# Reordering transposes, weight jobs and two pieces of work in a fused attention and FP4 feed-forward block

## The diff under test

The two last transposes of h of a tile (`hidden_transposes_b`) are split off and put behind the first piece of the next tile's gate/up, but for tile 5, whose transposes stay together, and the last two tiles. The weight jobs (up, first half of the channels, 512 columns) and (up, second half, 192 columns) trade slots 8 and 9. On ScalarE the relu and exponential of q1 go ahead of the copy of the numerators. The first piece of gate/up 1 goes ahead of the output product of tile 14.

```diff
 WEIGHT_JOBS_IN = {4: [("gu", 0, 0, 0)], 5: [("gu", 0, 1, 0), ("gu", 0, 0, 1)], 6: [("gu", 0, 1, 1)], 7: [("gu", 1, 0, 0)],
-                  8: [("gu", 1, 1, 0)], 9: [("gu", 1, 0, 1), ("gu", 1, 1, 1)], 11: [("wd", 0)], 13: [("wd", 1)], 14: [("wd", 2)]}
+                  8: [("gu", 1, 0, 1)], 9: [("gu", 1, 1, 0), ("gu", 1, 1, 1)], 11: [("wd", 0)], 13: [("wd", 1)], 14: [("wd", 2)]}
...
+                if "q0" in jobs:
+                    negative(g, 1)
+                    exponential(g, 1)
                 if is_own(s - 1) and s < TILES and not norm_first:
                     numerators_copied(s - 1)
...
                 if "q0" in jobs:
-                    for j in (1, 2, 3):
+                    for j in (2, 3):
                         negative(g, j)
                         exponential(g, j)
...
             def hidden_transposes(T):
+                hidden_transposes_a(T)
+                hidden_transposes_b(T)
+
+            def hidden_transposes_a(T):
                 p = T % 2
                 if T == 0:
                     pe.wait_ge(F["pad"], 1)
-                    for bank in (3, 4):
-                        take(bank, None)
+                    take(3, None)
                 pe.wait_ge(F["hq"], made(T, 0))
...
                 last.then_inc(F["hTa"], 1)
+
+            def hidden_transposes_b(T):
+                p = T % 2
+                if T == 0:
+                    take(4, None)
                 pe.wait_ge(F["hq"], made(T))
...
                     numerators(TILES - 1)
+                    gate_up(1, (0,))
                     output_product(TILES - 2)
-                    gate_up(1, (0, 1))
+                    gate_up(1, (1,))
                     numerators_by_token(TILES - 1)
...
                     gate_up(2, (1, 2))
-                    hidden_transposes(0)
+                    hidden_transposes_a(0)
...
                 else:
-                    gate_up(T, (0, 1))
+                    gate_up(T, (0,))
+                    hidden_transposes_b(T - 3)
+                    gate_up(T, (1,))
                     if T - 3 in REST_ON_TENSOR:
                         hidden_rest(T - 3)
                     gate_up(T, (2,))
...
-                    hidden_transposes(T - 2)
+                    hidden_transposes_a(T - 2)
+                    if T == OWN - 1:
+                        hidden_transposes_b(T - 2)
```

## The computation

```python
h = _layernorm(x) * (1 + ca) + sa                 # ca, sa, ga, ... from silu(c) @ wmod; ga, gb kept away from 0
x = x + ga * attention(h)
h = _layernorm(x) * (1 + cb) + sb
x = x + gb * ffn(h)

# attention: 16 heads of 16, phi = elu + 1
kv_prefix = jnp.cumsum(jnp.einsum('bhnd,bhne->bhnde', k, v), axis=2)
k_prefix = jnp.cumsum(k, axis=2)
out = einsum(q, kv_prefix) / (einsum(q, k_prefix) + 1e-6);  merged @ Wo.T + bo

# ffn: 256 -> 704 -> 256; fp4 = blocks of 16, scaled by max/6, rounded to 0 .5 1 1.5 2 3 4 6, scaled back
gate, y = fp4(h) @ fp4(w_gate).T, fp4(h) @ fp4(w_up).T
return fp4(silu(gate) * y) @ fp4(w_down).T
```

## Baseline

| what | value |
|---|---|
| time, median of 3 (lowest to highest) | 186.76 us (186.66 to 187.11) |
| the profiled execution: time / span of the slowest core | 186.44 us / 184.6 us |
| spans of the eight cores | 180.7 to 184.6 us |
| granted TensorE clock, mean of a core | 0.981 to 1.0 |
| busy: TensorE / VectorE / GpSimd / ScalarE | 92% / 77% / 59% / 56% |
| chain that ended last: TensorE / VectorE / issue / GpSimd / ScalarE | 44% / 18% / 12% / 12% / 9% |

### Its profile

How to read it: one execution, slowest core, us unless ns; L and a number is a source line. 1 busy time by engine, 2 the same in 40 slices (tenths; PEclk the granted TensorE clock), 3 DMA queues, 4 the chain that set the end, 5 groups by cost and what they waited for, 6 DMA issues and landing times.

```text
span 184.6 us, 3450 instructions; the slowest of 8 cores (180.7 to 184.6 us)
## 1 busy us (share of the span) xinstructions
PE 169.3 (92%) x1204; PEld 129.2 (70%) x1204; DVE 142.3 (77%) x320; ACT 103.2 (56%) x205; POOL 109.5 (59%) x139
## 2 busy tenths in 40 slices
PE   3869898999899997899999999999999999999994
PEld 3857354563369673468877778786879788888983
DVE  1277889875977897358587889899798999966982
ACT  2204797968896964927276853663446355344340
POOL 3268457189818782532437869769658867444550
PEclk9996999999999999999999999999999999999999
DMA  4899980000000000000000000000000000000012
GB/s 103 246 327 288 297 276 20 2 0 0 2 0 4 0 0 4 0 0 4 2 0 5 0 4 0 0 4 0 0 0 28 5 28 0 32 2 28 0 50 67
DMA packets 6677, 8.43 MB, mean 46 GB/s; under 512 B 514, under 2 KB 5506, under 8 KB 6660
## 3 DMA queue, kind: packets, MB, share of 16 engines
q1 hardware_dynamic: 6512, 8.19, 14.5%
q10 hardware_dynamic: 148, 0.01, 0.1%
HBM read 7.16 MB, written 1.05 MB: 44 GB/s over the span
## 4 chain that ended last, share of the span: by engine, by line
PE 44%; DVE 18%; issue 12%; POOL 12%; ACT 9%; DMA 3%; ACTq 0%; POOLq 0%; DVEq 0%
PE banks L1184 12%; PE banks L1256 6%; PE banks L1094 4%; DMA brow<-kv_bias 3%; PE banks L1022 2%; PE banks L1042 2%; PE banks L1004 2%; PE banks L995 2%; POOL qv L404 2%; PE banks L1101 2%; POOL guL L427 2%; PE banks L1056 2%; POOL raw_gu L420 2%; POOL rstd L398 2%; PE banks L1051 2%
## 5 line engine op out<-in xcount | busy, mean ns | idle before, releaser
L1184 PE MATMUL banks<-guH,f_xqTH 128*128 128x512 f32 (+1 forms) x48 | 19.3, 402 | 0.5 <-DVE f_ha L1573 0.3
L454 POOL TENSOR_SCALAR_AFFINE_SELECT sT<-sT 128x1024 f32<-128x1024 f32 x8 | 8.8, 1094 | 17.7 <-ACT sT L793 17.6
L1184 PE MATMUL banks<-guL,f_xqTH 128*128 128x512 f32 (+1 forms) x48 | 18.0, 375 | 0.0
L964 PE MATMUL banks<-wqkv,hT 128*128 128x512 f32 x32 | 15.7, 612 | 0.9 <-ACT banks L661 0.9
L509 POOL TENSOR_TENSOR f_hv<-f_h,f_hr 128x704 f32<-128x704 f32 (+2 forms) x10 | 12.1, 1213 | 7.3 <-DVE f_hr L1593 7.1
L995 PE MATMUL banks<-hT,wqkv 128*128 128x512 f32 x32 | 14.9, 602 | 1.4 <-ACT gu_whole L629 1.4
L499 POOL TENSOR_TENSOR f_ha<-f_ha,f_hnsc 128x704 f32<-128x704 f32 (+2 forms) x10 | 11.5, 1149 | 7.3 <-DVE f_ha L1573 6.9
L1184 PE MATMUL banks<-guH,f_xqTL 128*128 128x512 f32 (+1 forms) x48 | 13.8, 376 | 0.0
L1256 PE MATMUL banks<-wdH,hqTH 128*128 128x256 f32 x48 | 12.6, 292 | 0.1
L1256 PE MATMUL banks<-wdL,hqTH 128*128 128x256 f32 x48 | 12.1, 282 | 0.0
L1428 DVE SCALAR_TENSOR_TENSOR phiT<-banks,bqk,ex 128x512 f32<-128x512 f32 x8 | 5.9, 748 | 8.0 <-ACT ex L684 8.0
(11 more groups left out here) (181 smaller groups left out, 505.9 us busy)
## 6 DMA issues: line engine op xcount, KB each, us to landing
phiT<-x_first SPq DMA_DIRECT2D x2, 512.0 KB, 9.1
X<-x_own SPq DMA_DIRECT2D x2, 512.0 KB, 10.1
wmod_sb<-wmod SPq DMA_DIRECT2D x1, 1024.0 KB, 11.8
out<-X SPq DMA_DIRECT2D x8, 128.0 KB, 1.7
raw_d<-w_down SPq DMA_DIRECT2D x1, 704.0 KB, 11.2
raw_gu<-w_gate SPq DMA_DIRECT2D x1, 640.0 KB, 8.7
raw_gu<-w_up SPq DMA_DIRECT2D x1, 640.0 KB, 10.7
wmod_sb<-wmod SPq DMA_DIRECT2D x1, 512.0 KB, 8.7
```

The source lines that it names most:

```text
L454: nc.gpsimd.affine_select(out=b, in_=b, compare_op=ALU.is_ge, fill=0.0, base=0, pattern=[[0, HPC], [1, P]], channel_multiplier=-1).then_in ...
L964: last = nc.tensor.matmul(b, hT[:, g % 2, kc, tok], wqkv[:, kc, D:3 * D], start=(kc == 0 and t < BIAS_FROM), stop=(kc == DC - 1 and t >= B ...
L1184: last = nc.tensor.matmul(banks[:, base + piece, 0:w], x[:, T // 2 % 2, kc, p, :], g[:, kc, lo:lo + w], start=(n == 0), stop=(n == len(pro ...
```

## Timing with the edit

New time over old: 0.9848, so faster.

The changed kernel takes 184.35 us (median of 6, 182.93 to 184.81) against 187.02 us for the kernel before (median of 6 beside it): ratio 0.9848, 95% interval 0.9802 to 0.9893, so 2.7 us by the medians and faster, clear of the noise. The profiled execution took 184.73 us.

The account below looks back on a forecast made before the run. TensorE, busy for 92% of the span, was taken to set the pace. 186.8 - 1.3 (slot 10) - 0.4 (q1's relu) - 0.4 (feed-forward) = 184.7 us; predicted 184.6 us, range 183.4 to 186.2.

Parts of the forecast that it names:

- Main cause: Slot 10, attention: q0 waits 1.35 us for a PSUM bank because two narrow weight jobs share scratch columns; traded slots end it.
- Its size: Slot 10, attention: the gain from ending q0's wait for the bank, taken as 1.3 us.
- q1's place: Attention, output product's bank wait: q1's relu goes ahead of the 0.58 us numerators copy on ScalarE; 0.4 us counts.
- Most of it kept to the end: Behind the output product TensorE works without gaps to the end of attention, so most of 1.7 us is kept.
- The feed-forward part: Last two transposes: the moved piece fills idle times of 0.30 and 0.45 us; 0.4 of 0.75 us counted, VectorE nearly full.
- The way to a slower kernel: ScalarE's absolute values held up some 0.4 us in five tiles, slots 11 to 15 swallow slot 10's gain: 187.8 us; slower 0.06.

## Review

### Why the prediction was nearly right, and where it wasn't

**Main cause: right.** The prediction said that in slot 10 ScalarE can't copy a weight job out of its PSUM bank until GpSimd has subtracted the job before, because both use the same scratch columns, that TensorE's product q0 (the first half of the next queries) waits for that bank, and that the traded slots end this. The trade alone took 2.2 us off (183.8 against 185.99 us). With nothing traded and only a second set of scratch columns added, the kernel took 183.74 us: the shared columns are the cause, and the trade is one way to stop sharing. The prediction named the subtraction's 0.87 us; of ScalarE's 2.46 us of idling the larger part went by before that, as GpSimd had other work first and began to subtract at 69.05 us what had been copied by 67.56 us.

**Its size: too small.** The prediction took 1.3 us, the idle time that TensorE's row shows. The trade shortened the stretch from the first scores of the core's own half to the last by 1.9 us. Of this 1.67 us lie between the scores of slot 10 and the output product (10.69 to 9.02 us), more than the 1.35 us of idle time: without the wait q0's product starts 0.3 us behind the start of the transposes before it and overlaps with them, while the idle time is counted from their end, and those transposes themselves start 0.2 us sooner. The other 0.2 us lie between the scores of slot 8 and those of slot 10 (8.00 to 7.77 us); with the second scratch and the jobs in their old slots they don't come (8.01 us).

**q1's place: right.** The prediction gave 0.4 us to q1's relu going ahead of the copy of the numerators on ScalarE; alone, this shortened the attention slots by 0.5 us in the trace, too little to show in the total (ratio 0.9985, 0.9952 to 1.0019). The output product's wait for it begins 7.1 us behind the start of q0 (77.70 against 70.62 us), not the four microseconds of the prediction; nothing was worked out from that.

**"Most of it kept to the end": right.** The attention slots are 2.4 us shorter, and the feed-forward part, which begins that much earlier, takes 67.9 us in both kernels.

**The feed-forward part: the step that failed.** The prediction saw that VectorE's loop (its quantising of h from tile to tile, through ScalarE and GpSimd) bounds the last tile as tightly as TensorE, and still counted 0.4 of the 0.75 us that TensorE stood idle before the last two transposes of a tile. They brought some 0.1 us by the trace; in the total that part of the change alone measured 1.0001 (0.9980 to 1.0023). The idle times were filled, and gate/up got 0.7 us shorter; then the transposes of tile 6 waited 0.77 us for GpSimd's scaled h, and the tail grew by 0.7 us. The loop kept its steps: VectorE's first rounding instructions of tiles 4, 5 and 6 start at 155.66, 162.98 and 169.71 us before and at 154.10, 161.41 and 168.13 us after, each time 7.3 and 6.7 us apart. With that loop made shorter in both orders (block maxima of three tiles over 64 of 704 columns), the same reordering gained 0.5 us, 67.7 to 67.2 us. So two chains ended together here, and filling the gaps of one was worth next to nothing. The wait of 1.43 us that the prediction gave to each of the last tiles is there in tiles 5 and 6 alone (0.28 us in tile 4), and ScalarE, for which VectorE waited, was itself waiting for GpSimd's quotient.

**The way to a slower kernel: didn't come.** The prediction said that ScalarE, held at the copy of the postponed transposes, would delay its absolute values by some 0.4 us in each of five tiles. In tiles 1 to 6 they start as far behind GpSimd's quotient as before, within 0.02 us; in tile 5 at 160.62 us, 0.04 us behind it. The 187.8 us don't follow from that price either: five times 0.4 us with the gain of slot 10 lost, but the other two gains kept, is 186.8 + 2.0 - 0.8 = 188.0 us.

**The total: close, partly by luck.** Forecast 184.6 us, measured 184.35 us: an attention gain 0.7 us too small and a feed-forward gain 0.3 us too large partly cancel. The kernel before also varied by 1.0 us from one set of executions to the next (187.02 and 185.99 us).

### What to carry to other kernels

When an engine waits for a bank, follow the wait through the engine that empties it: here TensorE waited for ScalarE, which waited for GpSimd to be done with a scratch tile, and 192 more columns were as good as a new order (183.74 and 183.8 us). Judge a reordering by stretches between the same instructions in one core: they show 0.5 us that the total hides. And before counting an idle time in a loop, see whether another engine's loop keeps the same step; here it did, and the time came back as a wait further on.

### What the runs showed of the hardware that wasn't expected

The wait of 1.35 us seems to cost twice on some cores. Four kernels have it: the kernel before, that with q1's relu and exponential moved alone, that with the feed-forward part reordered alone, and that with VectorE's maxima cut short in the old order. In 6 of their 32 core traces TensorE's clock fell at q0, whose four matmuls then took 3.38 to 3.66 us instead of 1.98 us. In the 32 of the four kernels without the wait, none did. Six traces are few, and why these cores and not the others is open. Core 1 of the kernel before, by stretches (us; busy us of PE, PEld, DVE, ACT, POOL; granted clock, DMA share, GB/s):

```profile
60.00:64.00 4.00, 4.00 (x56) 3.42 (x53) 3.90 (x6) 4.00 (x9) 3.28 (x5) 1.00 0.00 0
64.00:68.00 4.00, 2.37 (x20) 1.48 (x20) 3.84 (x10) 1.09 (x5) 3.21 (x5) 0.91 0.00 0
68.00:70.00 2.00, 2.00 (x3) 0.67 (x2) 1.37 (x2) 0.00 (x0) 0.00 (x0) 0.50 0.04 8
...
71.00:72.00 1.00, 1.00 (x33) 0.79 (x31) 0.00 (x0) 0.97 (x2) 0.00 (x0) 1.00 0.00 0
```

From 64 to 68 us TensorE was busy for 2.37 of 4 us; the clock fell within that stretch (mean 0.91), stood at 0.50, that is 1.2 GHz, from 68 to 70 us, and was back at 2.4 GHz by 71 us. Such a core's stretch from first to last scores was 50.7 to 50.9 us, not 49.2 us (with q1's relu moved 50.1 us, not 48.7 us). The Trainium skill, "TensorE: Matmul & The Clock Gate", Part 1, has the array's clock gated by how busy it was lately, with half and full speed as its levels; the 0.50 and 1.00 of these rows agree. The slowest core in the profiled execution with the feed-forward part reordered alone was such a core (183.7 us), in that of the kernel before it was another (184.6 us). How much of the gain in the total comes from the clock was not separated.
